# Unread products in TensorE's idle gaps, in a kernel of cross attention and two local-attention layers

## What was changed

Products whose result nothing reads are added to TensorE's order in four places: 12 after GpSimd has zeroed `topp` and ahead of the wait for the first weights, 7 after the weights' transpositions, 10 in each of the steps 2 to 5 ahead of the token transpositions, and 24 in step 0 of each layer's `qk_T`. There the wait for the rotated q and k (`l_rot`) now stands behind the products. All are bfloat16 products on 128 rows, of 256 columns in three of the places and of 128 columns in the steps 2 to 5. Waits on `setup_p`, `setup_a` and `setup_b` cover the tiles that they read.

```diff
--- before.py
+++ after.py
@@ -355,11 +355,18 @@
             begin(eng, x_tr, x_qp, x_kp, x_vp, x_s, x_topt, x_st, x_pv, x_wo,
                   l_ht, l_qk, l_vp, l_qkt, l_s, l_pt, l_pv, l_ot, l_wo, f_sh, f_t, f_w1, f_w2)
 
+            def keep_clock(dst, lhs, rhs, count):
+                for _ in range(count):
+                    eng.matmul(dst, lhs, rhs, start=True, stop=True)
+
+            eng.wait_ge(setup_p, 3)
+            keep_clock(ps[:, 3, 0:256], topp[:, 0, :], topp[:, :, :].rearrange("p a b -> p (a b)"), 12)
             eng.wait_ge(wx_loaded, 16 * 6)
             eng.wait_ge(setup_q, 4)
             for i in range(4):
                 mm = eng.transpose(ps[:, 0, i * 128:(i + 1) * 128], wx_in[:, i, :], ident[:, :])
             mm.then_inc(setup_t, 1)
+            keep_clock(ps[:, 3, 0:256], topp[:, 0, :], topp[:, :, :].rearrange("p a b -> p (a b)"), 7)
             eng.wait_ge(setup_e, 1)
             eng.wait_ge(const_in, 16 * N_CONST)
             eng.matmul(ps[:, 1, 0:128], bc(bvcol[:, :], [128, 128]), wx[:, 3, :], start=True, stop=True).then_inc(setup_t, 1)
@@ -502,6 +509,9 @@
                     scores(1)
                 if active(X_PV):
                     weigh()
+                if X_QK <= t < X_PV:
+                    eng.wait_ge(setup_a, 1)
+                    keep_clock(ps[:, BO, 384:512], identb[:, :], identb[:, :], 10)
                 if active(X_IN):
                     tokens_T()
 
@@ -564,9 +574,12 @@
                 def qk_T():
                     s = t - L_SCORE
                     g = layer * NS + s
-                    eng.wait_ge(l_rot.sem, after(l_rot, g))
                     eng.wait_ge(l_sub.sem, after(l_sub, g - 1))
                     eng.wait_ge(l_exp1.sem, after(l_exp1, g - 1))
+                    if s == 0:
+                        eng.wait_ge(setup_b, 2)
+                        keep_clock(ps[:, LB_S, 0:256], identb[:, :], bandm[:, 0:256], 24)
+                    eng.wait_ge(l_rot.sem, after(l_rot, g))
                     for i in range(2 * INNER // 128):
                         mm = eng.transpose(ps[:, LB_S + i // 4, (i % 4) * 128:(i % 4 + 1) * 128],
                                            rot[:, s % 2, i * 128:(i + 1) * 128], ident[:, :])
```

## The computation

```python
# x, ctx: 32 x 128 x 128, float32
x = x + xattn(layernorm(x), ctx)            # 16 heads of 8, rotary, softmax over 128 keys
y = layernorm(x)
for l in range(2):                          # 8 heads of 64
    h = shift_token(y)
    q, k, v = split(h @ wqkv[l])            # 128 -> 3 * 512
    q, k = rotary_xpos(l2norm(q) * qs[l], l2norm(k) * ksc[l])
    y = y + local_attention(q, k, v) @ wo[l]   # window 64, looks back one window
    h = layernorm(shift_token(y)) * lg[l] + lb[l]
    a, g = split(h @ w1[l] + b1[l])         # 128 -> 2 * 341
    y = y + (a * gelu(g)) @ w2[l] + b2[l]
x = x + y
```

## The kernel as it stood

| what | value |
|---|---|
| median of 3 runs | 908.24 us (907.87 to 908.39) |
| profiled execution, its span | 908.21 us, 906.3 us |
| mean granted TensorE clock | 0.992 |
| TensorE matmul busy, whole span | 861.6 us (95%) |
| VectorE, ScalarE, GpSimd busy | 805.3, 687.7, 576.5 us |
| 16.01 to 22.64 us: TensorE, VectorE, GpSimd busy, clock | 6.63, 2.97, 3.33 us, 1.00 |
| 22.64 to 30.26 us: the same | 6.82, 4.77, 4.08 us, 1.00 |
| 41.22 to 47.54 us: the same | 6.32, 5.31, 4.15 us, 1.00 |
| 244 to 251 us: the same | 6.10, 6.70, 5.46 us, 0.55 |
| 578 to 584 us: the same | 5.10, 4.68, 6.00 us, 0.50 |

### Its profile

One profiled execution on the slowest core, in us unless ns is written; L12 is line 12 of the kernel. 1 busy time (PEld: TensorE's weight loads), 2 busy tenths in 40 slices (PEclk: granted clock), 3 DMA queues, 4 the chain that ended last, 5 costly groups with the idle time before them and its releaser, 6 DMA issues.

```text
span 906.3 us, 31726 instructions
## 1 busy us (share of the span) xinstructions
PE 861.6 (95%) x11818; PEld 753.0 (83%) x11818; DVE 805.3 (89%) x1827; ACT 687.7 (76%) x1649; POOL 576.5 (64%) x633
## 2 busy tenths in 40 slices
PE   5999999999889999999999899799999999998998
PEld 3688888888668888888888899678888888887998
DVE  3699999998799999999998787699999999997885
ACT  2576766676588999999987566688998999987664
POOL 4567777765576667766665344677766666774663
PEclk9999999999899999999999999899999999999999
DMA  7300100000000000000000000100000000000011
GB/s 201 98 3 3 38 8 3 3 4 3 2 2 3 2 3 3 2 2 3 2 3 2 13 2 2 24 3 2 3 2 3 3 2 3 2 3 2 25 33 40
DMA packets 17879, 12.57 MB, mean 14 GB/s; under 512 B 5012, under 2 KB 16192, under 8 KB 17728
## 3 DMA queue, kind: packets, MB, share of 16 engines
q1 hardware_dynamic: 17728, 10.54, 4.1%
HBM read 8.43 MB, written 2.10 MB: 12 GB/s over the span
## 4 chain that ended last, share of the span: by engine, by line
PE 38%; DVE 22%; POOL 20%; issue 16%; ACT 2%; DVEq 1%; SPq 0%; DMA 0%; POOLq 0%; ACTq 0%
POOL rn L1518 19%; DVE ss L1211 7%; PE ps L485 6%; PE ps L735 5%; PE ps L386 4%; PE ps L430 4%; DVE prob L1256 4%; DVE top L1246 4%; PE ps L719 2%; PE ps L721 2%; PE ps L376 2%; PE ps L720 2%; PE ps L381 2%; DVE rot L1235 1%; DVE ssc L1219 1%
## 5 line engine op out<-in xcount | busy, mean ns | idle before, releaser
L1509 POOL TENSOR_TENSOR t<-raw,tab 128x512 f32<-128x512 f32 x128 | 164.0, 1304 | 140.0 <-DVE rot L1235 134.9
L1518 POOL TENSOR_TENSOR rn<-ssc,nhalf 128x16 f32<-128x16 f32 x64 | 191.1, 2985 | 11.5 <-DVE ssc L1219 5.1
L1071 DVE TENSOR_REDUCE top<-ps 128x8 f32<-128x1024 f32 x64 | 78.0, 1219 | 14.3 <-PE ps L376 11.7
L528 PE MATMUL ps<-wr,hr 128*128 128x512 f32 x192 | 88.2, 459 | 0.0
L626 PEld LDWEIGHTS ps<-vl,probT 128*64 128x64 f32 x1024 | 64.6, 137 | 24.9 <-issue 21.1
L778 ACT ACTIVATE probX<-ps 128x1024 f32<-128x1024 f32 x64 | 65.9, 1029 | 24.7 <-PE ps L386 24.5
L1227 DVE TENSOR_TENSOR t<-t 128x1024 f32<-128x1024 f32 x64 | 78.4, 1225 | 3.4 <-POOL t L1509 1.2
L1201 DVE TENSOR_TENSOR t<-raw,tab 128x1024 f32<-128x1024 f32 x64 | 80.4, 1256 | 0.0
L1211 DVE TENSOR_REDUCE ss<-sq 128x16 f32<-128x1024 f32 x64 | 77.4, 1210 | 2.9 <-ACT sq L885 2.9
L878 ACT ACTIVATE raw<-ps 128x1024 f32<-128x1024 f32 x64 | 65.5, 1023 | 18.9 <-PE ps L530 18.8
L1235 DVE TENSOR_TENSOR rot<-t,rn 128x1024 f32<-128x1024 f32 x64 | 77.9, 1217 | 2.0 <-issue 2.0
(11 more groups left out here) (160 smaller groups left out, 2769.2 us busy)
## 6 DMA issues: line engine op xcount, KB each, us to landing
out_dram<-x_all SPq DMA_DIRECT2D x8, 256.0 KB, 2.3
wqkv<-L_ffn_wqkv_dram SPq DMA_DIRECT2D x2, 768.0 KB, 6.7
w<-L_ffn_w_dram SPq DMA_DIRECT2D x2, 341.0 KB
x_all<-x_dram SPq DMA_DIRECT2D x1, 512.0 KB, 5.4
y_all<-ctx_dram SPq DMA_DIRECT2D x1, 512.0 KB, 6.8
wol<-L_ffn_wo_dram SPq DMA_DIRECT2D x2, 256.0 KB, 5.1
x_all<-x_dram SPq DMA_DIRECT2D x1, 256.0 KB, 3.3
y_all<-ctx_dram SPq DMA_DIRECT2D x1, 256.0 KB, 4.2
```

The source lines that it names most:

```text
L528: eng.matmul(dst, hr[:, b, 0, :], wr[:, 0, w], start=True, stop=False)
L1071: eng.tensor_reduce(top[:, s % 2, 8 * half:8 * half + 8], ps[:, 2 * half:2 * half + 2, :].rearrange("p a (n k) -> p (a n) k", k=128), AX.X ...
L1509: eng.tensor_tensor(w[:, :, :, dst], r[:, :, :, src], bc(tab[:, 1:4:2, dst].unsqueeze(2), [128, 2, HL, H2]), ALU.mult)\
L1518: eng.tensor_tensor(rn[:, b, :], ssc[:, b, :], nhalf[:, :], ALU.pow).then_inc(l_rn.sem, 1)
```

## Expected

It took the first steps and each local attention's first transposition as bound by latency, with TensorE at its lower clock. Terms 7.6 - 1.1 + 2 = 8.5 us, taken as 7.5, gave 900.7 us, range 896.5 to 905.5.

## On the chip

The kernel needs nearly the same time, 0.44% less.

| what | before | after |
|---|---|---|
| median of 21 runs each | 908.14 us (907.11 to 908.62) | 901.72 us (900.78 to 908.98) |
| ratio, 95% interval | | 0.9956 (0.9944 to 0.9969) |
| profiled execution, its span | 908.21 us, 906.3 us | 907.19 us, 905.3 us |
| a later set on another chip | 908.21 us (17 runs) | 907.32 us (12 runs), ratio 0.9983 (0.9967 to 0.9999) |

The median hides what happened. The 21 executions before lie within about 1.5 us. Those after fall into two kinds: in the first set 11 of 21 between 900.78 and 901.72 us, the other 10 between 906.0 and 909.0 us, and nothing between. The median of 901.72 us is the slowest of the 11 short ones; one long execution more and it would have been 906.0 us. In the set on the other chip 2 of 12 were short. The mean granted clock goes with the kind: 0.994 to 0.996 in the 13 short ones, 0.983 to 0.992 in the 20 long ones.

A forecast was written before the change was run, and what follows sets the result against it.

The forecast's parts named there:

- Reaching 2.4 GHz ahead of the first projection: Kernel start: full-array products in idle stretches after GpSimd's clearing should bring TensorE to 2.4 GHz before the projection at 11.57 us.
- The length of a first step: First steps: 1.0 us scores, 0.6 us projection, about 3.3 us until GpSimd ends kT, 4.9 us in place of 6.6.
- The sum for all first steps: Start of the kernel: savings in the first steps and before 16 us add to 7.6 us, before the added products' cost.
- 1.1 us for the products in the steps: Steps with 10 added products at a time: perhaps 1.1 us of them lies on the path, subtracted from the gain.
- The clock may fall again ... I take 7.5: Thin second and third steps: the clock may fall again, so 7.5 us was taken in place of 8.5.
- Local attention, 1 us each: Two local attentions: 24 products about fill 2.86 us idle; 2.5 us TensorE time returns, 1 us each counted, VectorE being busy.
- The strongest way to the other side, 911 us: First steps: half-array scores keep 1.2 GHz, 40 slow products stand before token transpositions, 911 us; chance of slower 0.06.

## Review

### Why the prediction was right in direction and range, and where a step failed

The forecast was 900.7 us with a range of 896.5 to 905.5; the median of 21 runs was 901.72 us against 908.14, so direction and range held. But it spoke of one outcome, and there are two: short executions of about 901 us and long ones of about 907.5 us. That the median fell on the short side is luck: 11 of 21 executions were short, and a later set of 12 on another chip had 2 short ones and a median of 907.32 us, outside the range.

**Main cause.** The gain is TensorE's clock from about 15 to 33 us. Where the unread products keep it at 2.4 GHz there, an execution takes about 901 us; where it falls back to 1.2 GHz for that time, about 907.5 us. In traces of the two kinds of the same program, the 17 us from 15.5 to 32.5 us ran at a granted clock of 1.00 or of 0.50, and a first step took 4.99 or 7.36 us. With the products of the start alone the kernel again split into six executions that averaged 902.8 us and six that averaged 908.9 us; with those of the local attentions alone none was below 905.9 us and the median (908.11 us) was no better than before (907.96 us). Two of the 20 long executions (906.07 and 905.92 us) had a mean clock of 0.991 and 0.992 where the traced one had 0.986, so their clock went some other way, of which there is no trace.

**Reaching 2.4 GHz ahead of the first projection: right.** The four projections at 11.2 us took 1.16 us in both kinds, where they took 2.08 us before.

**The length of a first step: right, given the clock.** The sum said 4.9 us for the step of 6.6 us; in a short execution it took 4.99 us. The sum for all first steps, 7.6 less 1.1 us for the products in the steps, was 6.5 us, and 7.35 us had been gained by about 31.6 us. So the products cost less than was booked where the clock is full: TensorE was still idle for 1.99, 0.83 and 0.77 us behind the first three groups of ten.

**"The clock may fall again ... I take 7.5": the step that failed.** A possible fall was booked as a discount of one microsecond. In truth it decides nearly everything. After the first projections TensorE is idle for 1.99 us, until GpSimd has made the keys. 20 of 33 executions of the changed kernel were long ones; in the one with a trace the clock fell at 15.5 us, as the scores behind that gap began, and only 1.05 us had been gained by 38 us. With 36 more products in the gap all five executions took 899.3 to 901.8 us, and with these but without those of the local attentions all five took 901.6 to 905.0 us. Without the ten products a step the gap was 2.55 us, the clock fell inside it (at about 14.2 us), and none of eight executions was below 904.6 us. Filling the gap, then, is what kept the executions out of the long kind, ten of ten.

Why the same gap is harmless in one execution and costly in the next seems to follow how the clock stood to the program. In the long execution the seven products at 7.50 us still took 1.49 us, in the short one those at 7.31 us took 0.93 us: the clock had risen later, and fell at 15.5 us. The Trainium skill, page "TensorE: Matmul & The Clock Gate", section "Part 1: The HAM clock gate", says that the activity monitor's window is "free-running" and does not start over with the kernel, so that the point of change varies from run to run. The traces agree as far as they go: the same program rose before or within the same seven products. That this phase decides the fall is not shown. A late rise alone is not fatal: with 36 more products in the gap the seven took 1.70 us and the clock held. Nor is an early one alone enough: without the ten products a step the seven took 0.93 us and the clock fell.

**Local attention, 1 us each: half the sum, and not in the first.** By the starts of VectorE's instructions, in the short execution the first gave 0.1 us and the second 1.0 us; in the long one 0.2 and 0.85 us. TensorE's time did come back (eight transpositions in 1.09 us for 1.57), but in the first VectorE was busy 6.69 of 7 us, and TensorE waited for it 2.57 us instead of 1.22. In that wait the clock fell for about 3.4 us where it had been down for 6.8. With the 24 products alone the kernel showed nothing (ratio 0.9999, 0.9990 to 1.0008), though single executions reached 905.9 us and four went to 909.2 us. With the start changed they are worth more, since without them the earlier start itself is partly lost there: short executions took 901.2 us with them and 902.8 us without, and in the trace without them 1.2 us of the head start went in the two local attentions. Why they gave nothing by themselves stays open.

**A cost that the sum did not have.** About 1.1 us of the gain is lost again between 113 and 143 us of the kernel before, in both kinds: from 1.05 us to nothing in the long execution, from 7.35 to 6.2 us in the short one. That took the whole head start of the long kind; what it has left (1.0 us of span) is that of the local attentions. TensorE stopped for 1.15 us (0.68 us in the short one) in the middle of a run of sixteen products of one line, waiting for nothing that the profile shows:

```profile
115.12 0.72 PE L393 MATMUL ps<-qT,kT 32*128 32x128 f32 x9
116.98 0.37 PE L393 MATMUL ps<-qT,kT 32*128 32x128 f32 x1 [1.15 <-issue]
```

In the short execution, at the same instruction:

```profile
109.38 0.72 PE L393 MATMUL ps<-qT,kT 32*128 32x128 f32 x9
110.77 0.37 PE L393 MATMUL ps<-qT,kT 32*128 32x128 f32 x1 [0.68 <-issue]
```

Before, and with 36 more products, the sixteen ran through without a stop, and the head start of the latter stayed at 6.8 us all the way from 45 to 221 us. So it goes with how many instructions stand ahead of that one. What the stop waits for stays open; that it is a late load of instructions, in the stretch in which the next layer's tables are also being loaded, is a guess that no run tried.

**How near the short kind comes is luck in part.** The traced short execution gained 7.35 us in the first steps, lost 1.15 us in that stop's stretch and gained 1.1 us in the local attentions: 7.3 us, against the 7.5 taken. The first steps gave 0.85 us more than the sum had, the local attentions 0.9 us less, and the loss it did not have is about as large as its discount for the clock.

**The strongest way to the other side, 911 us, did not come as it was told, but single executions came near.** It had the scores keep TensorE at 1.2 GHz through all the first steps, and the products in the steps on top. Even the long kind runs from about 9 to 15 us at 2.4 GHz, and the ten products are partly hidden: its two slow steps were 0.73 and 0.12 us longer, not 1.04 each. But four of the 20 long executions took longer than the slowest of the 21 before (908.62 us), up to 909.15 us, and with the products of the start alone the long ones averaged 908.9 us and one took 911.1 us. Where the clock falls, the products are at best worth little.

### What to carry to other kernels

A clock that is raised must also be held: look for the longest idle stretch of TensorE between the rise and the first dense stretch, and fill that first; here 36 products in a gap of 2 us did it. Look at the list of single runs and their granted clocks, not at the median alone: a kernel whose executions fall in two kinds needs a trace of each before its profile explains anything. And a head start of an engine counts only as far as the next engine's queue: ask which wait takes it up, since the clock can fall in that new wait.

### What the runs showed of the hardware that was not expected

- The granted clock's column reads 1.00 up to its first recorded change. Before the change it read 1.00 from the start, while the durations of all products up to about 35 us were those of 1.2 GHz (2.08 us for four projections, 1.16 us later). The mean granted clock has the same flaw: 0.992 before leaves out those 35 slow us, and so it is higher than the 0.986 of the long execution after, which was the faster of the two. Early in a kernel, durations decide.
- TensorE can be busy without a break and stay at 1.2 GHz. In the long execution it was busy for all of 17.0 us from 15.5 to 32.5 us at 0.50; products on 32 of the 128 rows, mostly scores with two such groups at a time, were 9.9 us of it. Whether these are the reason was not tried.
- The same products at the same gap (1.99 us) held the clock in one execution and lost it in another.
